# DLRM tower: pair products read by distance in three tiles, a fourth feature looked up, dots in quarters, 13 features held

### What does this kernel compute?

```python
e = jnp.stack([tbl_0[ids[:, 0]], ..., tbl_26[ids[:, 26]]], axis=1)      # 512 x 27 x 128
interactions = jnp.einsum('bfd,bgd->bfg', e, e)
flat = interactions[:, triu_i, triu_j]                                  # 351 pairs, i < j
h = jnp.concatenate([e.reshape(512, -1), flat, dense_ctx], axis=1)      # 3456 + 351 + 16
h = jnp.maximum(h @ W_top1 + b_top1, 0.0)                               # 512 columns
h = jnp.maximum(h @ W_top2 + b_top2, 0.0)                               # 256 columns
y = h @ W_top3
```

### Which lines change?

Pairs are ordered by the distance of their two features around a ring of 27: 13 distances of 27 pairs. Three z tiles hold all of them in place of four, with dense values and bias in the rows left, and so one weight tile of the first layer goes. The scratch of a tile becomes one array of 729 pairs by 128 samples: four stores, each of 27 partitions, write runs of 32 floats, and the loads take whole rows of 128 floats, two loads for a z tile. The splits and sums of z come one step later; the dots of tiles 0 to 2 come in quarters in four steps, the first quarter behind the first feature sum of its step. The first feature of group 7 (GM) is looked up too, so its step gathers two features and joins them with the looked-up one; the order of the steps is changed, so that the groups with lookups are not last. HELD goes from 9 to 13, and W_SLOTS from 5 to 6.

```diff
 GX = G - 1
+GM = G - 2
+LOOKED = (GX * GF, GX * GF + 1, GX * GF + 2, GM * GF)
+NL = len(LOOKED)
-CHUNKS = GF * VC
+CHUNKS = NL * VC
-W_SLOTS = 5
+W_SLOTS = 6
...
-SEQ = SEQ[:-1] + ((0, GX), SEQ[-1]) + tuple((1, g) for g in (4, 5, GX, 6, 7))
-SEQ += tuple((t, g) for t in (2, 3) for g in (0, 1, 2, 3, GX, 4, 5, 6, 7))
+SEQ = SEQ[:-2] + ((0, GX), SEQ[-1], (0, GM)) + tuple((1, g) for g in (4, 5, GX, 6, GM))
+SEQ += tuple((t, g) for t in (2, 3) for g in (0, 1, 2, GX, 3, 4, GM, 5, 6))
...
-HELD = 9
+HELD = 13
...
-BLOCKS = ((0, 11), (11, 18), (18, 23), (23, 27))
-NZ = len(BLOCKS)
+FAR = F // 2
+DISTANCES = 4
+FROM = (1, 5, 9)
+EXTRA = ((FAR + 1, 0), (FAR, 0), (FAR, FAR))
+NZ = len(FROM)
+HALVES = ((0, 1), (2,))
...
+def looked(n):
+    return VC if n < 0 else (VC + VC // 2 + 2 * n if n < 7 else min(3 * n + 6, CHUNKS))
...
-        def store_dots(queue, r):
-            a, e = BLOCKS[r]
-            queue.dma_start(scratch[r], dots[:, a:e, :].rearrange("p g i -> p (g i)")).then_inc(dots_stored[r], 16)
+        def store_dots(queue, j):
+            dst = bass.AP(tensor=scratch.tensor, offset=j * QUAD, ap=[[P * F, F], [P, F], [1, QUAD]])
+            queue.dma_start(dst, dots[QUAD * j:QUAD * j + F, :, :]).then_inc(dots_stored, 16)
...
-            a, e = BLOCKS[r]
-            pairs, w = e * (e - a), (e - a) * QUAD
-            src = bass.AP(tensor=scratch[r].tensor, offset=0, ap=[[QUAD, pairs], [QUAD * w, 4], [1, QUAD]])
-            queue.dma_start(z[ROW0[r]:ROW0[r] + pairs, r, :].rearrange("p (j i) -> p j i", j=4),
-                            src).then_inc(z_loaded[r // 2], 16)
+            src = bass.AP(tensor=scratch.tensor, offset=FROM[r] * P, ap=[[P, DISTANCES], [P * (F + 1), F - 1], [1, P]])
+            queue.dma_start(z[ROW0[r]:TOP[r], r, :], src).then_inc(z_loaded[HALF_OF[r]], 16)
+
+        def load_extra(queue, r):
+            s, f = EXTRA[r]
+            src = bass.AP(tensor=scratch.tensor, offset=(f * (F + 1) + s) * P, ap=[[P * (F + 1), FAR], [1, P]])
+            queue.dma_start(z[TOP[r]:TOP[r] + FAR, r, :], src).then_inc(z_loaded[HALF_OF[r]], 16)
...
-                for c in range(GF):
+                for c in of_group(g):
                     f = g * GF + c
                     nc.gpsimd.indirect_dma_start(
...
-                if after(n, 5) is not None:
-                    split_z(after(n, 5), 0)
-                    split_z(after(n, 5), 1)
+                if after(n, 6) is not None:
+                    split_z(after(n, 6), 0)
+                    split_z(after(n, 6), 1)
...
+                if after(n, 7) is not None:
+                    sum_pairs_and_dense(after(n, 7))
                 for k in range(summed, features_summed(n)):
                     sum_feature(k)
-                    summed = k + 1
-                for h in range(2):
-                    if after(n, 1 + h) is not None:
+                    if k == summed and after(n, 1) is not None:
                         if n == LAST[0] + 1:
                             pe.wait_ge(pads_ready, 1)
-                        interact(after(n, 1 + h), h)
-                if after(n, 6) is not None:
-                    sum_pairs_and_dense(after(n, 6))
+                        interact(after(n, 1), 0)
+                summed = features_summed(n)
+                for part in range(1, 4):
+                    if after(n, part) is not None:
+                        interact(after(n, part), part)
```

More of the change, by code:

```diff
@@ L37 @@
 GATHERS = tuple(n for n in range(N) if SEQ[n][1] != GX)
-HELD = 9
+HELD = 13
 FIRST_HALF = 1
 BETWEEN = 2
-BLOCKS = ((0, 11), (11, 18), (18, 23), (23, 27))
-NZ = len(BLOCKS)
-AUX = 1 + NDENSE
-ROW0 = (0, 0, 0, AUX)
+FAR = F // 2
[3 more added lines that the diff above has]
+NZ = len(FROM)
+AUX = 11
+ROW0 = (0, 0, AUX)
+TOP = tuple(a + DISTANCES * (F - 1) for a in ROW0)
+DENSE = ((NZ - 1, 1, 0, AUX - 1), (0, TOP[0] + FAR, AUX - 1, NDENSE))
+HALVES = ((0, 1), (2,))
+HALF_OF = (0, 0, 1)
+LOADS = 2
 NW = F + NZ
@@ L49 @@
 ETI = P * F + QUAD - F
-W0 = NA - 2 * GF
+TABLE_HOMES = 6
+W0 = NA - TABLE_HOMES
 HOT0 = W0 - HOT_SLOTS // 2
@@ L57, with place, free_after @@
 TURNS = ((0, AT_START),)
-for n_ in range((NA - 3) // 2):
-    more = ((("t", 3 + n_ // 2),) if n_ in (0, 2, 4) else ()) + (("w", 3 + 2 * n_), ("w", 4 + 2 * n_))
+w_ = 3
+for n_ in range(NA // 2):
+    more = ((("t", 3 + n_ // 2),) if n_ in (0, 2, 4) else (("t", n_ + 1),) if n_ in (5, 6) else ()) + tuple(("w", k) for k in range(w_, min(w_ + (2 if n_ < 8 else 3), NA)))
+    w_ += len([x for x in more if x[0] == "w"])
     SPLITS += more
     TURNS += ((TURNS[-1][1], TURNS[-1][1] + len(more)),)
-assert sorted(SPLITS) == [("t", i) for i in range(2 * GF)] + [("w", i) for i in range(NA)]
+assert sorted(SPLITS) == [("t", i) for i in range(2 * NL)] + [("w", i) for i in range(NA)]
 DONE = {x: i + 1 for i, x in enumerate(SPLITS)}
-assert all(e * (e - a) + r <= P for (a, e), r in zip(BLOCKS, ROW0))
+assert all(e + FAR <= P for e in TOP) and TOP[0] + FAR + NDENSE - AUX + 1 <= P
 def features_summed(n):
     return min(GF * max(n, 1), GF * N - HELD)
+def looked(n):
+    return VC if n < 0 else (VC + VC // 2 + 2 * n if n < 7 else min(3 * n + 6, CHUNKS))
+def place(q):
+    return (q - CHUNKS) % HOT_SLOTS
+def free_after(k):
+    return max(q + 1 for q in range(CHUNKS) if k == W0 or HOT0 + place(q) // 2 == k)
 def built(n):
-    return min(VC + VC // 2 + 2 * (n + 1), CHUNKS)
-def looked(n):
-    return VC if n < 0 else min(VC + VC // 2 + 2 * n, CHUNKS)
+    return looked(n + 1) if n >= 0 else VC + VC // 2
 def build(nc, ids, ids_t, tables, w1_emb, w1_rest, w2, b2, w3, dense_t, scratch, out):
@@ L119, in build @@
         y_t = w_raw[0:T, 1, 0:P]
[L122 to L125, removed]
+        looked_up = sb("looked_up", [P, NL, B])
+        ids_int = looked_up[0:NL, 0, :].bitcast(i32)
+        one_row = w_hi[0:NL, HOT0 - 1, 0:NL * P]
+        ids_float = w_lo[0:NL, HOT0 - 1, :]
         table_row = sb("table_row", [P, VC])
@@ L131, in build @@
         h2_ps = bank("h2_ps")
-        look_ps = (dot_ps[0], dot_ps[1], dot_ps[0])
-        id_ps = (h2_ps, h1_ps[1], h2_ps)
+        look_ps = (dot_ps[0], dot_ps[1], dot_ps[0], dot_ps[1])
+        id_ps = (h2_ps, h1_ps[1], h2_ps, h2_ps)
         ids_loaded = sem("ids_loaded")
@@ L158, in build @@
         dots_copied = sem("dots_copied")
-        dots_stored = [sem(f"dots_stored{r}") for r in range(NZ)]
+        dots_stored = sem("dots_stored")
         dense_loaded = sem("dense_loaded")
@@ L194, in ones, with of_group @@
         def ones(q):
-            b = q % HOT_SLOTS
-            return (w_hi, w_lo)[b // 6][:, HOT0 + b % 6, :]
+            b = place(q)
+            return (w_hi, w_lo)[b % 2][:, HOT0 + b // 2, :]
+        def of_group(g):
+            return [c for c in range(GF) if g * GF + c not in LOOKED]
         def values(n):
@@ L201, in values @@
             if g == GX:
-                return looked_up[:, :, t * P:(t + 1) * P]
-            return tr_ps[GATHERS.index(n) % TR_BANKS][:, 0:GF * P].rearrange("p (f b) -> p f b", f=GF)
+                return ((looked_up[:, 0:GF, t * P:(t + 1) * P], slice(0, GF)),)
+            in_bank = tr_ps[GATHERS.index(n) % TR_BANKS][:, 0:GF * P].rearrange("p (f b) -> p f b", f=GF)
+            if g == GM:
+                return (looked_up[:, GF:NL, t * P:(t + 1) * P], slice(0, 1)), (in_bank[:, 1:GF, :], slice(1, GF))
+            return ((in_bank, slice(0, GF)),)
         def h1t_ps(t, h):
@@ L235, in load_w @@
                     half = VC // 2 * D
-                    src = tables[GX * GF + k // 2].rearrange("(p c) d -> p (c d)", p=P)[:, k % 2 * half:(k % 2 + 1) * half]
+                    src = tables[LOOKED[k // 2]].rearrange("(p c) d -> p (c d)", p=P)[:, k % 2 * half:(k % 2 + 1) * half]
                 elif k < F:
@@ L253, in _ @@
                     sp.wait_ge(z_ready, 2 * t)
-                sp.dma_start(z[1:AUX, NZ - 1, :], dense_t[:, t * P:(t + 1) * P]).then_inc(dense_loaded, 16)
+                for r, row, a, e in DENSE:
+                    sp.dma_start(z[row:row + e - a, r, :], dense_t[a:e, t * P:(t + 1) * P]).then_inc(dense_loaded, 16)
                 sp.wait_ge(dots_copied, 2 * (t + 1))
@@ L257, in _ @@
                     for h in range(2):
[L258 to L264, removed]
+                        sp.wait_ge(z_loaded[h], 16 * LOADS * len(HALVES[h]) * t)
+                for j in range(4) if t < T - 1 else (0, 1):
+                    store_dots(nc.sync, j)
+                sp.wait_ge(dots_stored, 64 * (t + 1))
+                for r in range(NZ):
+                    if r == 0 or t < T - 1:
+                        load_block(nc.sync, r)
+                    if r != 1 or t < T - 1:
+                        load_extra(nc.sync, r)
             sp.wait_ge(y_t_ready, 1)
@@ L292, in sample_major @@
                 t, g = SEQ[n]
-                if g == GX:
-                    act.wait_ge(lookup_copied, GF)
-                else:
+                if g >= GM:
```

(133 more changed lines are left out.)

8 lines of the change are left out of this document (4 added, 4 removed).

### What does the profiler show before the change?

The page is one execution under the profiler, slowest core; times in us unless marked ns, Lnnn a source line. Parts: engine busy times, 40 slices in busy tenths (PEclk is TensorE's granted clock), DMA queues, the critical chain, the costliest instruction groups (busy, mean ns, idle before and its releaser), DMA issues.

```text
span 153.8 us, 3845 instructions
## 1 busy us (share of the span) xinstructions
PE 138.8 (90%) x1619; PEld 108.1 (70%) x1619; DVE 77.3 (50%) x148; ACT 61.7 (40%) x132; POOL 95.6 (62%) x103
## 2 busy tenths in 40 slices
PE   6987969998777998899999999999999999899672
PEld 3745647766556876688877888889778888788451
DVE  4999999996454772465014255042223241242312
ACT  3456486655655955154123242242222422510030
POOL 3777787877777777777777777777777770000000
PEclk9999999999999999999999999999999999999999
DMA  4993468787666698255122454112223630006100
GB/s 115 286 386 116 119 192 255 243 241 258 196 182 197 200 286 208 73 166 114 54 54 57 121 122 93 53 51 57 61 61 98 161 80 17 4 4 163 21 0 1
DMA packets 19911, 19.86 MB, mean 129 GB/s; under 512 B 10735, under 2 KB 13619, under 8 KB 19894
## 3 DMA queue, kind: packets, MB, share of 16 engines
q1 hardware_dynamic: 15566, 13.01, 28.1%
q0 software_dynamic: 3072, 6.30, 16.5%
q10 hardware_dynamic: 1256, 0.31, 0.9%
HBM read 17.83 MB, written 1.77 MB: 127 GB/s over the span
## 4 chain that ended last, share of the span: by engine, by line
PE 53%; POOL 26%; issue 9%; DMA 7%; ACT 2%; DVE 1%; ACTq 0%; DVEq 0%
PE h_ps L515 37%; POOL rows L284 26%; PE dot_ps L546 7%; PE tr_ps L488 4%; PE h_ps L579 3%; DMA rows<-tbl_dram,idx 3%; DMA z<-scratch_dram 2%; DMA scratch_dram<-dots 1%; DMA idx<-ids_dram 1%; PE h_ps L568 1%; ACT emb_sm L302 1%; DVE dots L403 0%; ACT emb_hi L307 0%; DVE h L436 0%; DVE z_lo L416 0%
## 5 line engine op out<-in xcount | busy, mean ns | idle before, releaser
L284 POOL DMA_INDIRECT rows<-tbl_dram,idx x96 | 94.8, 987 | 30.5 <-issue 27.7
L515 PE MATMUL h_ps<-w_hi,emb_hi 128*128 128x512 f32 x108 | 44.7, 414 | 0.4 <-DVE w_lo L384 0.4
L515 PE MATMUL h_ps<-w_hi,emb_lo 128*128 128x512 f32 x108 | 42.6, 394 | 0.0
L515 PE MATMUL h_ps<-w_lo,emb_hi 128*128 128x512 f32 x108 | 42.3, 392 | 0.0
L302 ACT ACTIVATE emb_sm<-tr_ps 128x384 f32<-128x384 f32 x32 | 17.9, 560 | 55.5 <-PE tr_ps L488 55.5
L379 DVE TENSOR_TENSOR emb_lo<-tr_ps,emb_hi 128x384 fp32r<-128x384 f32 x32 | 17.8, 557 | 43.8 <-ACT emb_hi L307 43.8
L515 PEld LDWEIGHTS h_ps<-w_hi,emb_lo 128*128 128x128 f32 x108 | 20.3, 188 | 4.6
L515 PEld LDWEIGHTS h_ps<-w_hi,emb_hi 128*128 128x128 f32 x108 | 20.4, 189 | 4.3 <-DVE emb_lo L379 0.8
L515 PEld LDWEIGHTS h_ps<-w_lo,emb_hi 128*128 128x128 f32 x108 | 20.4, 189 | 3.5
L384 DVE TENSOR_TENSOR w_lo<-w_raw,w_hi 128x512 fp32r<-128x512 f32 x33 | 21.5, 690 | 0.0
L488 PE MATMUL tr_ps<-ident,rows 128*128 128x128 f32 x96 | 16.1, 279 | 4.7 <-DMA rows<-tbl_dram,idx 4.7
(11 more groups left out here) (57 smaller groups left out, 111.1 us busy)
## 6 DMA issues: line engine op xcount, KB each, us to landing
w_raw<-w_emb_dram SPq DMA_DIRECT2D x24, 256.0 KB, 3.2
rows<-tbl_dram,idx POOLq DMA_INDIRECT x96
w_raw<-w_rest_dram SPq DMA_DIRECT2D x4, 256.0 KB, 3.0
emb_sm<-tbl_dram SPq DMA_DIRECT2D x3, 256.0 KB, 3.1
emb_sm<-w_emb_dram SPq DMA_DIRECT2D x3, 256.0 KB, 6.3
w_raw<-tbl_dram SPq DMA_DIRECT2D x3, 256.0 KB
scratch_dram<-dots SPq DMA_DIRECT2D x4, 176.0 KB, 2.6
w_raw<-w_dram SPq DMA_DIRECT2D x2, 256.0 KB, 4.2
```

The lines of the kernel that those rows point to most:

```text
L284: nc.gpsimd.indirect_dma_start(out=rows[:, i % ROW_SLOTS, c, :], out_offset=None, in_=tables[f][:, :], in_offset=bass.IndirectOffsetOnAxis ...
L515: return nc.tensor.matmul(h1_ps[t % 2][:], lo if m == 2 else hi, (w_lo if m == 1 else w_hi)[:, w, :], start=start and m == 0, stop=stop an ...
```

### What were the times without the change?

| what | value |
|---|---|
| time, median of 3 runs | 155.18 us (155.06 to 155.29) |
| the profiled execution: time, span | 155.6 us, 153.8 us |
| TensorE (PE) busy | 138.8 us, 90% of the span |
| VectorE, ScalarE, GpSimd busy | 77.3 us, 61.7 us, 95.6 us |
| granted TensorE clock | full in every slice of the page |
| TensorE busy by stretch, us of each 20: 0 to 20, 20 to 40, 40 to 60, 60 to 80, 80 to 100, 100 to 120 | 16.42, 18.27, 16.89, 19.23, 19.84, 19.85 |
| VectorE busy from 20 to 40 and from 40 to 60 | 17.43 us, 10.87 us |
| chain of waits from 0 to 100 | gathers 39.9%, first-layer sums 29.4% |
| in the chain: three transposes; 82 dots of the 256 matmuls of a tile's dots | 0.33 us; 1.29 us |
| in the chain: VectorE's copy of the last half of the dots | 0.62 us |

### What happened to the run time?

The edit cost 12.2% of the run time.

The changed kernel took 175.92 us (median of 10 runs, 172.98 to 179.83) against 156.03 us for the kernel before in the same comparison. The ratio of the undisturbed runs of the two is 1.1216, with an interval of 1.1111 to 1.1322. The profiled execution took 174.07 us, with a span of 172.3 us against 153.8.

A forecast was written before the change was run, and what follows sets the result against it. Gathers were taken to bound the kernel up to about 58.6 us, then TensorE. Terms of -1.2 + 2.0 - 2.8 - 0.3 - 1.3 + 0.7 gave -2.9 us, less half a microsecond of gain for late arrival: 152.8 us, range 151.2 to 154.6.

The forecast's parts named there:

- the price of the trip: Dots' store may grow 1.5 us from 2.24, load shrink 1 us from 3.19; the longer fill was to cover that.
- the longer fill of held features: At the end, four more held features put 2.8 us of sums under the dots' trip, covering the store's growth.
- the sum: The forecast's total over the whole kernel: -1.2 + 2.0 - 2.8 - 0.3 - 1.3 + 0.7 = -2.9 us.
- The z products, 2.8 us less: Second stage, TensorE: z products fall from 12 to 9 in each of four tiles, 2.8 us less.
- The switch from gathers to sums, 1.2 us earlier: End of first stage: one gather goes there, so the switch to TensorE comes about 1.2 us earlier.
- The rival that was named, VectorE's extra work: 20 to 40 us: some 6.5 us more VectorE load, switch 3 to 4 us late, time 156 us; slower given 0.11.
- The forecast's terms for these parts, all but the z products: Switch -1.2, tile 0's dots +2.0, transposes -0.3, end wait for z -1.3, ScalarE's layout +0.7 us.
- The wait of 1.3 us for z at the end, to be filled by held features: At the end, four more held features put 2.8 us of sums under the dots' trip, removing the 1.3 us wait.
- half of tile 0's dots, about 2 us: Moves behind the switch, making room for the fourth lookup's products, and comes back there as a cost of 2 us.
- the wait for ScalarE's layout: Ahead of the last dots: one more step without sums makes TensorE wait about 0.7 us more.

The follow-up runs named there:

- run 42: Not a run's number: 42 counts products. The run meant is the changed kernel with the trip and schedule of the kernel before: 157.12 us, ratio 1.0115.

### Why was the prediction wrong?

**The main cause.** The dots' trip through device memory became too long for the room that TensorE has. With four stores from 27 partitions in runs of 128 bytes, a wait for all four, and six loads issued in turn, 9.6 to 11.2 us passed from the first store to the first split of z, against 5.5 to 7.0 us before; TensorE stood for 14.7 us in all, against 1.3. With the old stores, loads and four z tiles put back, and everything else of the change left in, the kernel took 157.04 us in place of 175.92, 0.6% above the kernel before.

**The step that failed: the price of the trip.** The prediction let the store grow by 1.5 us from 2.24 and the load shrink by 1 us from 3.19, and had the longer fill of held features cover that. Two errors lie in it. The sizes: from the first store to the first load it was 5.8 to 6.6 us, against 1.9 to 3.2 before, so the growth was 2.6 to 4.3 us, 3.7 for the last tile. Part of it is that the first load now waits for all four stores and no longer for one; with the four stores in long runs and nothing else changed the stretch was 3.3 to 4.1 us and the time 161.06 us. From the first load to the first split of z the last tile took 3.8 us against 3.5, tile 0 4.5 against 2.8, so the load didn't shrink although its runs were four times as long and fewer. And the place: the fill was compared with the trip for the last tile alone. Tiles 0 to 2 make the same trip, with room of 9.5, 8.9 and 6.6 us between their last dots and their z, into which the copy, the trip and the split, 12.5, 12.6 and 11.7 us, did not fit. The profile before showed that room: no wait for z there, but only some 9 to 11 us from dots to z. A path that is hidden is not a path without a limit.

**The schedule had no price for tiles 0 to 2.** The splits and sums of z come a step later, but that gave no more room. The last dots came a step later too, and z was summed at the head of the next step in place of the end of the one before, nearly the same moment. With the old schedule put back alone the kernel took 170.22 us, with a wait of 9.3 us for z. The schedule sharpened the loss; it didn't make it.

**The clock was not in the sum.** After a wait of 5.1 us for z the next nine products took 4.21 us, where they take 2.37 with the wait filled; the granted clock from 140 to 144 us was 0.50. TensorE's busy time rose by 7.7 us in all. With zero products run in the waits the clock stayed at full and the ratio to before fell from 1.1216 to 1.0973. Here an idle TensorE cost more than the time for which it was idle.

**The z products, 2.8 us less:** their number fell as forecast, from 12 to 9 for a tile. What that was worth could not show beside a wait of 14.7 us, and no run had three z tiles with a trip as short as before.

**The switch from gathers to sums, 1.2 us earlier: it came later.** In the changed kernel the rows that end this stage landed 0.6 us later (59.17 against 58.56). There is one gather fewer ahead of it, 37 in place of 38, but the gathers were slower: 41.4 us in all against 39.9. Three of them took about 2.0 us, before one did. From the chain of the kernel before, then of the changed one:

```profile
24.66 2.04 POOL rows L284
```

```profile
35.24 2.02 POOL rows L332
...
43.06 2.08 POOL rows L332
...
46.70 2.03 POOL rows L332
```

TensorE waited 0.8 and 0.3 us for the last two groups of these rows, so the gathers still set its pace. The rival that was named, VectorE's extra work, doesn't show as a wait here. VectorE was busy for 10.00 of 10 us from 20 to 30 and again from 30 to 40 us (10.00 and 7.43 before), but TensorE's longest wait for its one-hot columns was 1.3 us, as before, and no gather ahead of the switch waited for TensorE longer than the usual 0.3 us between two gathers. Why the gathers were slower stays open.

With both the old trip and the old schedule, so that only the fourth lookup, the order of steps, the sixth weight buffer and 13 held features were left, the kernel was 1.15% slower than before (1.0058 to 1.0171), some 1.8 us. The forecast's terms for these parts, all but the z products, add up to -0.1 us. By these figures the switch is nearly the whole difference: TensorE took it 0.5 us later there (59.43 against 58.90), not 1.2 us earlier, behind 37 gathers of 40.9 us in all.

**The wait of 1.3 us for z at the end, to be filled by held features:** that mechanism was right. In the same run 42 products went through without a gap. But sums that are held back don't vanish; they paid only if the stretch ahead became shorter, and the last dots began at 132.71 against 132.79 us. The 2.8 us of sums that left this stretch were made up by half of tile 0's dots, about 2 us, which moved behind the switch as forecast, by the later switch, and by the wait for ScalarE's layout, 0.4 us before and 1.2 in that run, as the sum had it.

### What carries over to other kernels?

When a transfer that lies hidden is made another way, take its room from the trace for every place where it happens, and price the whole trip: the issues in turn, the landing of the last store, the loads. Fewer and longer runs on one side are no gain where the other side pays with short runs from few partitions, and where every load must wait for all of the stores; look at the DMA share and the GB/s while the transfer runs alone. And reckon with slow products behind any longer wait of TensorE that you forecast.

### What did the runs show of the hardware?

- One store of 729 runs from 27 partitions held SyncE's queue for 0.81 us (median), one of 27 runs from the same partitions for 0.32 us. The number of runs alone doesn't set this: a store of 1,408 runs from 128 partitions, the first of its tile, held it for 0.38 us, one of 128 runs for 0.34.
- Runs of 128 bytes moved more slowly than long ones, and from 27 partitions more slowly than from 128: at most 136 and 207 GB/s in a stretch of 1 us, against 194 and 354 with runs of 3,456 bytes and of 512 to 1,408 bytes.
- After waits of 3.8, 5.1 and 2.6 us TensorE ran at the lower of its clock levels for a while (granted clock 0.53 from 104.8 to 108.2 us, 0.50 from 140 to 144, 0.57 from 162.1 to 165.8); after one of 3.2 us it did not (1.00 from 82.4 to 84.7). With zero products in place of most of the wait it stayed at full.
